# Second layer's attention: selection products in place of row transfers, and a new order of TensorE's work

## What was changed

QT and KT are no longer filled whole by POOL. The first four pairs of heads (groups 0 and 1) are made by products of `spread`, a 0/1 matrix of 16 bits which ACT writes ahead of the norm, with `split`; ACT copies K's with a bias that sets the shift rows, and DVE the first four of Q. The later pairs still go by transfers, all on SP's queue, in halves, and POOL sets their border rows (four fills) within the attention. Values and the second batch's projections become jobs, one per step, beside the first maxima. In each step the products with V stand between the scores of head 2 and head 3, and a context's turn comes there too. In the last 16 steps PE makes four products of 512 columns per step into `mx`, which nobody reads.

```diff
         block = s.block()
-        norm(block, buffers, c, 1, SA, CA)
         LOADS = 5 + 4
         @block.gpsimd
         def _(pool):
-            pool.memset(w.QT[:].bitcast(F32), 0.0)
-            pool.memset(w.KT[:].bitcast(F32), float(np.array([BIG, BIG], np.float16).view(np.float32)[0]))
+            pool.memset(w.spread[:].rearrange("p j i q k -> p (j i q k)").bitcast(F32), 0.0).then_inc(cleared, 1)
+            pool.memset(w.big[:], 0.0).then_inc(cleared, 1)
+            pool.wait_ge(cleared, 2)
+            pool.memset(w.big[SHIFT_ROW:ROWS], BIG).then_inc(cleared, 1)
+            pool.wait_ge(cleared, 3)
+            pool.memset(w.big[ROWS + SHIFT_ROW:P], BIG).then_inc(cleared, 1)
+            pool.wait_ge(cleared, 4)
+        @block.scalar
+        def _(act):
+            act.wait_ge(cleared, 1)
+            for part in range(2):
+                for pair in range(4):
+                    rows = c.identh[:].rearrange("r (a q d p) -> r a q d p", a=2, q=2, p=4)[:, :, 0, :, pair]\
+                                      .unsqueeze(2).broadcast_to([P, 2, 2, HD1])
+                    to = w.spread[:, 0, part, pair].rearrange("r (a s i d) -> r a s i d", a=2, i=2, d=HD1)
+                    act.copy(to[:, :, 0:2, part, :], rows)
+                    to = w.spread[:, 1, part, pair].rearrange("r (a i s d) -> r a i s d", a=2, s=2, d=HD1)
+                    act.copy(to[:, :, part, :, :], rows)
...
+        norm(block, buffers, c, 1, SA, CA)
...
-        def load_rows(eng, b, which, T, arrived):
+        PROJ = [(b, half, which) for b in range(B) for half in range(2) for which in (1, 0)]
+        MOVES = [(1, half, pair) for half in range(2) for pair in range(2)] + \
+                [(which, half, pair) for pair in (2, 3) for half in range(2) for which in (1, 0)]
+        JOBS = [("project", n) for n in range(4)] + [("move", n) for n in range(len(MOVES))] + \
+               [("values", n) for n in range(4)] + [("project", n) for n in range(4, 8)]
+        FIRST_JOBS = 8
+        def moves_until(n):
+            return sum(kind != "project" for kind, _ in JOBS[:n + 1])
...
+        def load_rows(sp, b, q):
             tokens = slice(b * S, (b + 1) * S)
+            for which, T in ((1, w.KT), (0, w.QT)):
+                for a in range(2):
+                    for slot, part in enumerate(SLOT_PARTS[which]):
+                        row, r = ROWS * a + HD1 * slot, ROWS * a + 32 * q
+                        pair = b * (H // 2) + 4 * q
+                        sp.dma_start(T[row:row + HD1, pair:pair + 4, :], split[r:r + 32, part, which, tokens])\
+                          .then_inc(rows_in[b][q], 16)
...
         @block.sync
         def _(sp):
             sp.wait_ge(lo_done, 4)
-            load_rows(sp, 0, 0, w.QT, q_in)
+            load_rows(sp, 0, 1)
+            load_shift(sp, 0)
             sp.wait_ge(lo_done, 8)
-            load_rows(sp, 1, 0, w.QT, q_in)
-            load_rows(sp, 1, 1, w.KT, k_in)
-            for G in range(GROUPS):
-                sp.wait_ge(taken, taken_by["lowest", G])
-                for a in range(2):
-                    row = ROWS * a + SHIFT_ROW
-                    sp.dma_start(w.QT[row:row + 2, 2 * G:2 * G + 2, :],
-                                 shift[G % 2][4 * TPB * a:4 * TPB * (a + 1), :]).then_inc(shifted, 16)
+            load_rows(sp, 1, 0)
+            load_shift(sp, 1)
+            load_rows(sp, 1, 1)
+            for G in range(2, GROUPS):
+                load_shift(sp, G)
...
         @block.gpsimd
         def _(pool):
             pool.memset(V[:], 0.0).then_inc(cleared, 1)
             pool.wait_ge(cleared, 1)
-            pool.memset(V[:, :, :, HD1:HD1 + 1], 1.0).then_inc(ones_set, 1)
+            pool.memset(V[:, :, :, HD1:HD1 + 1], 1.0).then_inc(cleared, 1)
+            pool.wait_ge(cleared, 2)
+            n = 0
+            for T, value in ((w.QT, 0.0), (w.KT, float(np.array([BIG, BIG], np.float16).view(np.float32)[0]))):
+                for a in range(2):
+                    rows = slice(ROWS * a + SHIFT_ROW, ROWS * (a + 1))
+                    pool.memset(T[rows, 4:].rearrange("p q k -> p (q k)").bitcast(F32), value).then_inc(bordered, 1)
+                    n += 1
+                    pool.wait_ge(bordered, n)
...
         @block.tensor
         def _(pe):
-            for n, (b, half, which) in enumerate(PROJ):
+            def job(n):
+                kind, k = JOBS[n]
                 if n >= RINGS:
-                    pe.wait_ge(lo_done, n - RINGS + 1)
-                t0 = b * S + half * BANK
-                pe.matmul(st[n % RINGS][:], w.wqk[:, which, :], c.hT[:, t0:t0 + BANK], start=True, stop=True)\
-                  .then_inc(projected, 1)
-            for q in range(4):
...
+                    wait_bank(pe, n)
+                out = st[n % RINGS]
+                if kind == "project":
+                    b, half, which = PROJ[k]
...
+                elif kind == "move":
+                    which, half, pair = MOVES[k]
+                    pe.wait_ge(lo_done, 2 * half + 2 - which)
+                    last = move(out[:], which, half, pair)
...
+                    if k == 0:
+                        pe.wait_ge(cleared, 2)
+                    for t in range(4):
+                        last = pe.matmul(out[:, t * P:(t + 1) * P], c.hT[:, (4 * k + t) * P:(4 * k + t + 1) * P], w.wv[:],
+                                         start=True, stop=True)
                 last.then_inc(projected, 1)
+            def move(out, which, half, pair):
+                for part in range(2):
+                    last = pe.matmul(out, w.spread[:, which, part, pair, :],
+                                     split[:, part, which, half * BANK:(half + 1) * BANK],
+                                     start=(part == 0), stop=(part == 1))
+                return last
...
+            for n in range(FIRST_JOBS):
+                job(n)
+                if n in (5, 7):
+                    for pair in range(2):
+                        out = slot()
+                        pe.wait_ge(lo_done, n - 3)
+                        move(out[:, 0, :], 0, (n - 5) // 2, pair).then_inc(filled, 1)
...
                 out = slot()
-                if u % STEPS == 0 and p == 0 and g == 0:
-                    pe.wait_ge(q_in[b], 16 * ROW_DMAS)
-                    pe.wait_ge(k_in[b], 16 * ROW_DMAS)
+                if p == 0 and G == 0 and u in (0, 4):
+                    pe.wait_ge(moved, 2 if u == 0 else 4)
+                    pe.wait_ge(taken, 2 if u == 0 else 4)
+                if p == 0 and G == 1 and u % STEPS == 0:
+                    pe.wait_ge(moved, len(MOVES))
+                if p == 0 and G >= 2 and u % (2 * STEPS) == 0:
+                    pe.wait_ge(rows_in[b][g // 2], 16 * ROW_DMAS)
+                    pe.wait_ge(bordered, 4)
...
-            def scores(e, p):
+            def scores(e, heads):
                 G = e // STEPS
                 half, j, first, width = columns(e)
-                if e % STEPS == 0 and p == 0:
+                if e % STEPS == 0 and heads[0] == 0:
                     pe.wait_ge(shifted, 16 * SHIFT_DMAS * (G + 1))
-                if e == 0 and p == 0:
-                    pe.wait_ge(ones_set, 1)
-                    pe.wait_ge(v_copied, 4)
-                n = 4 * e + 2 * p
-                if n > 0:
-                    pe.wait_ge(exped, n - 1)
+                n = 4 * e + heads[-1]
+                if n >= RINGS:
+                    pe.wait_ge(exped, n - RINGS + 1)
+                else:
+                    pe.wait_ge(lo_done, len(PROJ))
                 q0 = half * BANK + first
                 k0 = j * P
-                for a in range(2):
-                    rows = slice(ROWS * a, ROWS * (a + 1))
-                    pe.matmul(st[(n + a) % RINGS][:, 0:width], w.KT[rows, 2 * G + p, k0:k0 + P],
-                              w.QT[rows, 2 * G + p, q0:q0 + width], start=True, stop=True).then_inc(scored, 1)
+                for h in heads:
+                    rows = slice(ROWS * (h % 2), ROWS * (h % 2 + 1))
+                    pair = 2 * G + h // 2
+                    pe.matmul(st[(4 * e + h) % RINGS][:, 0:width], w.KT[rows, pair, k0:k0 + P],
+                              w.QT[rows, pair, q0:q0 + width], start=True, stop=True).then_inc(scored, 1)
...
+            def unread(u, a):
+                rows = slice(ROWS * a, ROWS * (a + 1))
+                if u == N:
+                    pe.wait_ge(taken, last_maximum)
+                pe.matmul(mx[a][:, 1, :], w.QT[rows, 0, 0:P], w.KT[rows, 0, 0:BANK], start=True, stop=True)
             for u in range(TOTAL):
                 e = u - OFF
-                for p in range(2):
-                    if 0 <= e < N:
-                        scores(e, p)
-                    if u < N:
-                        maxima(u, p)
-                if u >= TURN and (u - TURN) % STEPS == 0 and (u - TURN) // STEPS < GROUPS:
-                    turn_lowest((u - TURN) // STEPS)
```

(137 more changed lines are left out.)

## The program it belongs to

```python
h = _layernorm(x, axis=-1) * (1 + ca) + sa
# _L1_attn_ref(h, ...):  B, S = 2, 1024; N_HEADS, HEAD_DIM = 16, 8
q = split_heads(lora_linear(x, wq, aq, bq))     # x @ w.T + (x @ a.T @ b.T) / 16
k = split_heads(lora_linear(x, wk, ak, bk))
v = split_heads(lora_linear(x, wv, av, bv))
scores = jnp.einsum('bhqd,bhkd->bhqk', q, k) / jnp.sqrt(jnp.float32(HEAD_DIM))
scores = jnp.where(causal, scores, -jnp.inf)
attn = jax.nn.softmax(scores, axis=-1)
ctx = jnp.einsum('bhqk,bhkd->bhqd', attn, v)
return lora_linear(ctx, wo, ao, bo)
```

## Where the time went without the edit

| what | value |
|---|---|
| median of 3 runs | 1448.12 us (1447.37 to 1448.95) |
| profiled execution, its time / its span | 1450.15 us / 1448.3 us |
| busy over the span | PE 1113.5, DVE 845.4, ACT 684.7, POOL 308.2 us |
| norm of the second layer's attention begins | 881.52 us |
| first projection of Q and K | 909.82 us |
| first matmul for the maxima | 955.60 us |
| exponentials, L1449 | 384, 167.5 us busy, 133.4 us idle before them |
| maxima, L1491 and L1486 | 138.5 and 38.1 us busy |

### One profiled run, no edit

The page is one execution under the profiler, slowest core; times in us unless marked ns, Lnnn a source line. Parts: engine busy times, 40 slices in busy tenths (PEclk is TensorE's granted clock), DMA queues, the critical chain, the costliest instruction groups (busy, mean ns, idle before and its releaser), DMA issues. The chain is left out here.

```text
span 1448.3 us, 26232 instructions
## 1 busy us (share of the span) xinstructions
PE 1113.5 (77%) x8745; PEld 685.8 (47%) x8745; DVE 845.4 (58%) x1714; ACT 684.7 (47%) x1550; POOL 308.2 (21%) x313
## 2 busy tenths in 40 slices
PE   5859999999886999999587992537888877522862
PEld 3436677766444766776366862312222221221552
DVE  6956777774884777777332338158777781353110
ACT  2865666664684666665221111205666676400310
POOL 2850000000780000000140025200111111103775
PEclk9989999999997999999788996658999997755896
DMA  4021231110004223210117940350000000041342
GB/s 138 1 70 48 86 92 58 58 58 0 1 0 117 60 60 95 79 58 0 35 60 220 281 127 20 40 66 13 2 2 2 2 2 1 7 118 16 75 66 23
DMA packets 80511, 81.63 MB, mean 56 GB/s; under 512 B 9728, under 2 KB 62896, under 8 KB 80304
## 3 DMA queue, kind: packets, MB, share of 16 engines
q1 hardware_dynamic: 69744, 71.54, 17.9%
q0 software_dynamic: 6656, 6.43, 2.8%
q10 hardware_dynamic: 4032, 2.62, 1.0%
HBM read 34.22 MB, written 8.47 MB: 29 GB/s over the span
## 5 line engine op out<-in xcount | busy, mean ns | idle before, releaser
L609 DVE TENSOR_REDUCE negmax<-score 128x1 f32<-128x128 f32 (+7 forms) x256 | 193.9, 757 | 135.3 <-PE score L555 133.6
L1449 ACT ACTIVATE PT<-st 128x512 f32<-128x512 f32 (+3 forms) x384 | 167.5, 490 | 133.4 <-PE st L1362 130.0
L642 ACT ACTIVATE prob<-score,negmax 128x128 f32<-128x128 f32 (+7 forms) x256 | 190.9, 746 | 68.3 <-DVE negmax L609 65.8
L552 PE MATMUL score<-Ks,Qs 128*128 128x512 f16 (+3 forms) x768 | 172.7, 335 | 25.4 <-DMA Vs<-V 21.6
L582 PE MATMUL ctx_ps<-probT,Vs 128*64 128x128 f32 x2304 | 178.3, 283 | 0.0
L397 POOL TENSOR_TENSOR turned<-by_cos,by_sin 128x256 f32<-128x256 f32 x128 | 112.9, 903 | 305.4 <-DVE by_sin L372 303.2
L566 PE MATMUL probT_ps<-identf,prob 128*128 128x128 f32 x1152 | 171.3, 276 | 0.0
L1491 DVE TENSOR_REDUCE parts<-mx 128x2 f32<-128x1024 f32 (+3 forms) x160 | 138.5, 901 | 28.7 <-PE mx L1343 27.6
L598 ACT COPY probT<-probT_ps 128x128 f32<-128x128 f32 (+2 forms) x192 | 81.5, 424 | 126.0 <-PE probT_ps L566 126.0
L582 PEld LDWEIGHTS ctx_ps<-probT,Vs 128*64 128x64 f32 x2304 | 120.9, 136 | 39.1 <-issue 37.2
L566 PEld LDWEIGHTS probT_ps<-identf,prob 128*128 128x128 f32 x1152 | 124.1, 142 | 14.6 <-issue 2.1
(11 more groups left out here) (254 smaller groups left out, 1727.3 us busy)
## 6 DMA issues: line engine op xcount, KB each, us to landing
w_up<-L_ffn_W SPq DMA_DIRECT2D x48, 256.0 KB, 3.3
Qs<-Qp SPq DMA_DIRECT2D x16, 512.0 KB, 3.2
Qs<-Qp SPq DMA_DIRECT2D x32, 256.0 KB, 5.0
Ks<-Kp SPq DMA_DIRECT2D x16, 512.0 KB, 5.4
Vs<-V SPq DMA_DIRECT2D x16, 512.0 KB, 6.0
w_down<-L_ffn_W SPq DMA_DIRECT2D x24, 256.0 KB, 3.8
QT<-split SPq DMA_DIRECT2D x16, 128.0 KB
w_up<-L_ffn_w SPq DMA_DIRECT2D x8, 256.0 KB, 3.5
```

The source lines that it names most:

```text
L552: pe.matmul(out[:, k0:k1], Qs[a][:, order, h, i * P:(i + 1) * P], Ks[a][:, h if k_heads > 1 else 0, k0:k1], start=(order == 0), stop=(orde ...
L609: dve.tensor_reduce(negmax[:, n % 4:n % 4 + 1], score[n % 2][:, 0:width[p]], AX_X, ALU.max, negate=True).then_inc(maxed, 1)
L642: act.activation(prob[n % 2][:, 0:width[p]], score[n % 2][:, 0:width[p]], ACT.Exp, bias=negmax[:, n % 4:n % 4 + 1], accum_out=total[:, p % ...
L1449: act.activation(PT[e % RINGS][:, r, 0:width], st[n % RINGS][:, 0:width], ACT.Exp)\
```

## On the chip

Run time went down by 4.1%.

The changed kernel takes 1388.92 us (median of 4 runs, 1386.42 to 1390.99) against 1448.44 for the kernel before beside it; the ratio is 0.9589, with a 95% interval of 0.9572 to 0.9607. The forecast was 1389, between 1374 and 1408. The profiled execution took 1389.73 us, with a span of 1387.9 us.

What follows compares the result with a forecast made beforehand. Norm, start and steps were taken to set the attention's time, with no engine full mid-attention, each waiting for others. Savings of 10 + 30 + 8 + 11 = 59 us take 1448 to about 1389 us, between 1374 and 1408.

Steps and rivals of the forecast that it cites:

- Norm, forecast 10 us off: In the norm: moving POOL's fills of QT and KT away frees DVE's 13.13 us variance operation and ACT's wait; 10 us off.
- Start, forecast 36 us less 6: Attention's start: with selection products the first maxima begin near 920 instead of 955.60 us; 36 off, 6 charged, net 30.
- The charge of 6 us for jobs: First 16 steps, some 31 us and DVE's: twelve PE jobs and four DVE splits, with the values, add 6 us.
- Order within the steps, forecast 8 us: In the steps: products put between two scores let ACT work meanwhile; 1.2 us a group, 8 us in all.
- a group takes about 26 us: Middle steps: a group's length about 26 us, with PE busy 20.46, DVE 21.40 and ACT 17.43.
- Tail, forecast 11 us through the clock: Last 16 steps: unread products should keep PE's clock up, so about 46 us becomes about 35; 11 us off.
- The prediction's way to a slower kernel: Half clock in first 16 steps and late steps, PE-limiting jobs, late transfers and fills eat 36, 10, 15 us: about 1452.

## Afterwards

### Why the prediction was right, and which steps of it were off

The main cause of the 59.5 us is the start of the attention, where TensorE no longer waits for transfers of rows. Before, its first matmul for the maxima came 45.8 us after the first projection, released by the last transfer of rows into KT; after, TensorE lays these rows out itself by the selection products, and that matmul comes 9.5 us after the projection: 36.3 us. The second is the norm ahead of it, 12.0 us, the third the last 16 steps (the tail), 9.0 us, the fourth the steps between the first exponential and the last maximum, 5.8 us. The first 16 steps took 1.2 us more, and stages outside the attention's steps some 1.6 us more (0.4 ahead of it, 1.3 behind). 36.3 + 12.0 + 9.0 + 5.8 - 1.2 - 1.6 = 60.3 us, with the rounding of the starts the 60.4 by which the two spans differ.

- **Norm, forecast 10 us off: right, 12.0.** The step was that POOL's two fills of QT and KT, 6.92 us each, hold VectorE's operation on the variance (13.13 us before, 0.17 after). With the fills alone put back that operation took 13.14 us, the stage 28.5 us in place of 16.3, and the kernel 1400.88 us, 12.0 more. ScalarE's sixteen small copies ended ahead of the square they might have delayed, which then waited 0.52 us for VectorE: they cost nothing, and 10 us was 2 too little. The Trainium skill, SBUF — State Buffer, section "Who interferes with whom", says that VectorE in a mode with two ports and GpSimd hold a shared pair of ports exclusively, and the other "fully blocks"; the trace agrees, as with the fills put back the stall ends with the second of them (891.17 + 6.93 = 898.10 us, next instruction 898.16). Not every VectorE operation is held: the subtractions that write the low halves took 0.69 us each while POOL filled V (898.90 to 905.83 us), and 0.69 us in the kernel before after its fill.
- **Start, forecast 36 us less 6: right, 36.3 less 1.2.** The selection products do remove the wait for transfers. But the reason was told as if nothing short of them would do. With transfers in place of selection, of 64 KB each in one queue and the first groups' ahead of all others, the first maxima came 24.3 us after the projection and the kernel took 1403.34 us. So 21.5 us can be had by waiting only for the 1 MB of rows needed first, in place of 2 MB, and selection adds 14.8 us.
- **The charge of 6 us for jobs (selection products, values, projections) moved into the first 16 steps: oversized; it was 1.2.** The prediction gave no working for it. That stretch had a granted clock of 0.61 and TensorE busy 19.70 of 32 us; with the jobs in it the clock was 1.00, TensorE was busy 24.65 of 33 us for 167 recorded matmuls in place of 115, and VectorE with 30.44 us stayed the limit. In the kernel with transfers, which has only values and projections there, the clock was 0.84 and then 0.54, and the stage took 36.0 us instead of 33.9. That goes with the clock carrying the extra work, but no run took the jobs out alone: the changed kernel also reaches this stretch without the idle wait of TensorE just ahead of it (22.25 us in the kernel before, 14.77 with transfers), so the cause of its clock stays open.
- **Order within the steps, forecast 8 us: right in kind, 5.8 us.** With the products with V at the end of the step again the kernel took 1394.97 us, 6.1 more, and these steps 207.3 us against 201.3; with the unread products gone too, 207.4. What the new order shortens is TensorE's wait for a free bank of scores: over the whole attention these matmuls waited 46.0 us for exponentials in the kernel before and 7.3 in the changed one. 1.2 us a group was an estimate; 5.8 over some 6.7 groups is 0.9. The prediction also said that a group takes about 26 us. That is the length of the window it read; 80 steps in 207.1 us make 31.1 us for the 12 steps of a group. The sum does not use it.
- **Tail, forecast 11 us through the clock: 9.0, with the mechanism half right.** That the tail was slow for its clock (mean 0.70 before, 1.00 after) is borne out. That the unread products are what keeps it up is not: without them alone the kernel took 1390.29 us, the clock was 0.91 and the tail 38.1 us against 37.3. With products last and the unread ones kept it was 39.6 us at a clock of 1.00; with both undone 46.0 us at 0.66. The two edits do the same job twice: the order by leaving TensorE fewer idle times, the unread products by filling them. With neither, the matmuls for scores waited 10.6 us in the tail for exponentials, with the order alone 5.5. The step that failed is the one that gave the whole gain to the unread products; beside the new order they are worth 0.8 us of tail, and nothing that the times of the kernel can show.

The matmuls for scores, before and after, show the shorter wait (busy us, mean ns, then idle time before them and its releaser):

```profile
L1362 PE MATMUL st<-QT,KT 64*128 64x512 f16 (+3 forms) x384 | 68.5, 353 | 47.2 <-ACT PT L1449 46.0
...
L1442 PE MATMUL st<-QT,KT 64*128 64x512 f16 (+3 forms) x384 | 94.0, 329 | 10.3 <-ACT PT L1553 7.3
```

The waits in the steps up to the last maximum, before and after, total us, times, longest:

```profile
PEld st L1362 <- ACT PT L1449: 94.4, 123, 1.4
ACT PT L1449 <- PE st L1362: 59.6, 71, 3.0
PE st L1362 <- ACT PT L1449: 35.3, 68, 0.9
...
PEld st L1442 <- ACT PT L1553: 66.5, 125, 0.8
ACT PT L1553 <- PE st L1442: 56.6, 70, 3.1
```

With the products last in the changed kernel the weight load for scores waited 96.3 us and the matmul 35.3 again, ScalarE 58.9. So what went is TensorE's waiting; ScalarE's wait for scores is little changed.

The hit of the sum was partly luck: 11 and 8 us for tail and order were 4.2 too high together, the charge of 6 us for the jobs 4.8 too high, the norm 2 too low, and the 1.6 us lost outside these stages were not in it.

Apart from that the total was sound because each stage was priced by its own rows and the stages follow each other: a stage's gain passed on nearly whole. The prediction's way to a slower kernel, put at about 1452 us (its terms, 1389 + 36 + 10 + 15, make 1450), was that the clock stays at half in the first 16 steps and late transfers hold the later groups. It did not occur. The clock there was 1.00, and the second group's shift rows, in the queue behind sixteen transfers issued from 941 us, were sent at 964.08 us, just after VectorE had written them (963.78 + 0.27 us); ScalarE waited at most 1.5 us at a time in the 25 us that followed.

### What to carry to other kernels

Where a stage waits for a large transfer, first ask for only what the next steps need and put it first in the queue; here that, with smaller transfers in one queue, was 21.5 of 36.3 us, and building the rows by a selection product the rest. Look in the trace for small VectorE operations that last as long as a fill of GpSimd beside them, even when their results are not related, and move the fill; here it cost 12 us. When TensorE idles in short waits and its granted clock is down, reorder real work into the gaps before adding work that nobody reads; then measure whether the extra work still buys anything.

### What the runs showed of the hardware

- TensorE's clock fell without any long idle time. In the last 16 steps of the kernel before, TensorE waited at most 0.9 us at a time ahead of a matmul for scores, and up to 1.7 us ahead of a weight load for them. It was busy 9.61 of 13 us from 1195 us on at a clock of 1.00 (2.4 GHz); the next 13 us had a mean of 0.63, and those after them 0.50 (1.2 GHz). With the new order and no unread products it was busy 31.43 of 38 us at a mean of 0.91. The Trainium skill, TensorE: Matmul & The Clock Gate, section "What's actually happening", says that the throttled state is the default and that activity releases it; the trace agrees, as products that nobody reads took the tail's clock from 0.66 to 1.00. The kernel with neither edit of the tail took from 1390.82 to 1405.51 us, with mean granted clocks of 0.915 and 0.905 over the span. Where in those executions the clock differed isn't shown, as only one of them has a trace.
- With transfers of eight rows the mean busy share of the DMA engines was only about a half: 0.53 at 74 GB/s in the kernel with transfers in place of selection, from 906 to 922 us, and 0.52 at 60 GB/s in the kernel before, from 917 to 955 us. The Trainium skill, DMA: Bandwidth & Descriptors, section "Why a DMA increments its semaphore by 16 and not by 1", says that a transfer is spread over the largest number of engines up to 16 that divides the slowest dimension of both sides, which for eight rows is 8. The share agrees with that, though the profile does not count the engines. Whether sixteen rows a transfer would halve the 17.7 us that the 1 MB of rows took there from issue to use was not tried.
- More work can cost little time: the first 16 steps took up the work of selection products, values and projections for 1.2 us, at a granted clock of 1.00 where it had been 0.61. What raised the clock there was not isolated.
